# The last chunk's tail in four pieces, its rows written by indexed stores of GpSimd

## What was changed

For the last chunk alone, the copy, the transposes and the add are each done in four pieces of 128 tokens, with one semaphore per step and a bank of its own for each piece. SyncE stores only the first three chunks. GpSimd numbers the 512 output rows at the start (`iota`) and writes the last chunk's rows with four indirect DMAs of 128 rows, one behind each piece's add.

```diff
@@ -59,6 +59,7 @@
     ROUTE = 9
     LAG = 4
     UPR, GR, HLR = 3, 3, 6
+    TAIL = NT
     VLOW = [0, 1, 3, 6, 9, 13, 16, NF - 1]
     GLOW = [f for f in range(NF) if f not in VLOW]
 
@@ -152,6 +153,7 @@
         zd = sb("zd", [P, S])
 
         xn_t = sb("xn_t", [P, S])
+        row_of = sb("row_of", [P, NT], mybir.dt.int32)
         lg = sb("lg", [P, NT, E])
         gt = sb("gt", [P, NT, E, E])
         eq = sb("eq", [P, NT, E, E])
@@ -180,6 +182,7 @@
         T, MID, Y = bank[1], bank[2], bank[7]
         UP = [bank[0], bank[3], bank[4]]
         CB = [bank[5], bank[6]]
+        TAIL_T = [bank[0], bank[3], bank[5], bank[6]]
 
 
         in_ctx, in_rows, in_wkq, in_wv, in_wg, in_ffn, out_stored = sems(
@@ -222,10 +225,13 @@
             "up_done cw_spread gelu_done scaled g_hi_ready v_lo_ready g_lo_ready")
         down_done = sem("down_done")
         y_copied, y_turned, y_added = sems("y_copied y_turned y_added")
+        tail_copied, tail_turned, tail_added = sems("tail_copied tail_turned tail_added")
+        out_scattered, rows_numbered = sems("out_scattered rows_numbered")
 
         block = ctx.enter_context(nc.Block())
 
         x_v = x.rearrange("b (j p) d -> p (b j) d", p=P)
+        out_rows = out.rearrange("b s d -> (b s) d")
         out_v = out.rearrange("b (j p) d -> b p j d", p=P)
 
         @block.sync
@@ -244,10 +250,11 @@
             sp.dma_start(w_down[:, 0:FH, :], W2.rearrange("(h f) d -> f h d", f=P)).then_inc(in_ffn, 16)
             sp.dma_start(w_down[:, FH:NF, :], Wd.rearrange("e (h f) d -> f (e h) d", f=P)).then_inc(in_ffn, 16)
             sp.dma_start(wg_sb[:], Wg).then_inc(in_wg, 16)
-            for c in range(B):
+            for c in range(B - 1):
                 sp.wait_ge(y_added, c + 1)
                 sp.dma_start(out_v[c], y_out[:, c * NT:(c + 1) * NT, :]).then_inc(out_stored, 16)
-            sp.wait_ge(out_stored, 16 * B)
+            sp.wait_ge(out_stored, 16 * (B - 1))
+            sp.wait_ge(out_scattered, 16 * NT)
 
         @block.gpsimd
         def _(pool):
@@ -263,6 +270,7 @@
 
 
             nc.gpsimd.memset(vals_hi[:].bitcast(fp32), 0.0).then_inc(pads_zeroed, 1)
+            nc.gpsimd.iota(row_of[:], pattern=[[P, NT]], base=(B - 1) * S, channel_multiplier=1).then_inc(rows_numbered, 1)
             nc.gpsimd.memset(attn_hi.bitcast(fp32), 0.0).then_inc(pads_zeroed, 1)
             pool.wait_ge(powers_ready, 1)
 
@@ -338,6 +346,11 @@
             with pool.Fori(1, B - 1) as c:
                 chunk(c, None)
             chunk(B - 1, B - 1)
+            pool.wait_ge(rows_numbered, 1)
+            for j in range(NT):
+                pool.wait_ge(tail_added, j + 1)
+                nc.gpsimd.indirect_dma_start(out_rows, bass.IndirectOffsetOnAxis(ap=row_of[:, j:j + 1], axis=0),
+                                             y_out[:, (B - 1) * NT + j, :], None).then_inc(out_scattered, 16)
 
         @block.scalar
         def _(act):
@@ -525,7 +538,10 @@
             with act.Fori(1, B - 1) as c:
                 chunk(c, None)
             chunk(B - 1, B - 1)
-            copy_y(B - 1)
+            act.wait_ge(down_done, NF * B)
+            for i in range(TAIL):
+                part = slice(i * S // TAIL, (i + 1) * S // TAIL)
+                nc.scalar.activation(y_t[:, part], Y[:, part], ACT.Copy).then_inc(tail_copied, 1)
 
         @block.vector
         def _(dve):
@@ -931,7 +947,12 @@
             with dve.Fori(1, B - 1) as c:
                 chunk(c, None)
             chunk(B - 1, B - 1)
-            store(B - 1)
+            for i in range(TAIL):
+                dve.wait_ge(tail_turned, i + 1)
+                own = slice((B - 1) * NT + i * NT // TAIL, (B - 1) * NT + (i + 1) * NT // TAIL)
+                nc.vector.tensor_tensor(y_out[:, own, :], x_tok[:, own, :],
+                                        TAIL_T[i][:, 0:S // TAIL].rearrange("p (j d) -> p j d", d=D),
+                                        ALU.add).then_inc(tail_added, 1)
 
         @block.tensor
         def _(pe):
@@ -1234,7 +1255,12 @@
             with pe.Fori(1, B - 1) as c:
                 chunk(c, None)
             chunk(B - 1, B - 1)
-            turn_y(B - 1)
+            for i in range(TAIL):
+                pe.wait_ge(tail_copied, i + 1)
+                for j in range(NT // TAIL):
+                    at = i * NT // TAIL + j
+                    last = nc.tensor.transpose(TAIL_T[i][:, j * P:(j + 1) * P], y_t[:, at * P:(at + 1) * P], ident[:])
+                last.then_inc(tail_turned, 1)
 
 
 # ---- launch: one core; inputs and outputs as the reference has them ----
```

## What the kernel has to compute

```python
# x: (4, 512, 128), ctx: (4, 77, 128); D = 128, F = 256, E = 8 experts, top 2
x = x + slot_attention(layernorm(x), ctx)      # 3 rounds of attention over ctx, each with a GRU cell
xt = layernorm(x)
probs = softmax(xt @ Wg);  cw = weights of the top 2 experts, normalised, 0 elsewhere
moe    = sum over e of cw[:, e] * (gelu(xt @ Wu[e]) @ Wd[e])
shared = gelu(xt @ W1) @ W2
out = x + shared + moe                         # (4, 512, 128)
```

## The kernel as it stood

| | us |
|---|---|
| median of 3 runs | 269.51 |
| the 3 runs | 269.4, 269.51, 271.34 |
| the profiled execution: its own time | 271.27 |
| the profiled execution: span of the trace | 269.5 |

### One profiled run, no edit

The page is one execution under the profiler, slowest core; times in us unless marked ns, Lnnn a source line. Parts: engine busy times, 40 slices in busy tenths (PEclk is TensorE's granted clock), DMA queues, the critical chain, the costliest instruction groups (busy, mean ns, idle before and its releaser), DMA issues.

```text
span 269.5 us, 3974 instructions
## 1 busy us (share of the span) xinstructions
PE 242.4 (90%) x1180; PEld 188.1 (70%) x1180; DVE 217.1 (81%) x497; ACT 168.2 (62%) x309; POOL 112.8 (42%) x96
## 2 busy tenths in 40 slices
PE   7859998988899888999888898999879999799993
PEld 5646767866777667877666676788657886578872
DVE  4694669898999989899899998978977879755562
ACT  2434667676675767675865657757547585477771
POOL 7453545324552355302115833264421644315650
PEclk9975999999999999999999999999979999799999
DMA  6930000000000000000000000010000100001001
GB/s 190 325 103 4 0 0 1 2 0 0 1 0 0 0 0 0 2 0 0 4 0 1 0 0 4 0 39 0 4 0 0 39 0 0 0 0 40 2 0 39
DMA packets 7934, 5.39 MB, mean 20 GB/s; under 512 B 435, under 2 KB 7407, under 8 KB 7919
## 3 DMA queue, kind: packets, MB, share of 16 engines
q1 hardware_dynamic: 6687, 4.62, 6.0%
q10 hardware_dynamic: 1232, 0.59, 0.8%
HBM read 4.16 MB, written 1.05 MB: 19 GB/s over the span
## 4 chain that ended last, share of the span: by engine, by line
PE 44%; DVE 24%; issue 20%; POOL 7%; ACT 2%; DMA 1%; DVEq 0%; POOLq 0%; ACTq 0%
PE bank L940 9%; PE bank L941 8%; PE bank L942 8%; POOL g_lo L334 6%; DVE fac_hl L705 5%; PE bank L1018 3%; PE bank L1033 3%; DVE work L923 3%; DVE xn_tok L571 2%; PE bank L1059 2%; PE bank L1051 2%; PE bank L976 2%; DMA x_tok<-in_x_dram 1%; PE bank L1043 1%; DVE zd L619 1%
## 5 line engine op out<-in xcount | busy, mean ns | idle before, releaser
L334 POOL TENSOR_TENSOR g_lo<-work,g_hi 128x512 fp32r<-128x512 f32 x40 | 52.5, 1318 | 73.4 <-ACT g_hi L489 73.2
L923 DVE TENSOR_TENSOR work<-work,bank 128x512 f32<-128x512 f32 x64 | 43.7, 683 | 18.3 <-ACT work L515 17.4
L489 ACT ACTIVATE g_hi<-work 128x512 fp32r<-128x512 f32 x72 | 45.3, 629 | 19.4 <-DVE work L923 18.8
L515 ACT ACTIVATE work<-bank 128x512 f32<-128x512 f32 x72 | 42.6, 593 | 20.9 <-PE bank L942 14.8
L285 POOL TENSOR_TENSOR fac<-stat,powers 128x4 f32<-128x4 f32 x12 | 13.7, 1144 | 50.2 <-DVE stat L674 50.2
L940 PE MATMUL bank<-in_lo,w_hi 128*128 128x512 f32 (+1 forms) x72 | 31.4, 436 | 3.2 <-DVE work L923 3.2
L940 PE MATMUL bank<-g_lo,w_hi 128*128 128x512 f32 x72 | 29.7, 412 | 1.8 <-POOL g_lo L334 1.0
L941 PE MATMUL bank<-in_hi,w_lo 128*128 128x512 f32 (+1 forms) x72 | 29.1, 404 | 0.0
L941 PE MATMUL bank<-g_hi,w_lo 128*128 128x512 f32 x72 | 28.9, 401 | 0.0
L942 PE MATMUL bank<-in_hi,w_hi 128*128 128x512 f32 (+1 forms) x72 | 28.9, 401 | 0.0
L942 PE MATMUL bank<-g_hi,w_hi 128*128 128x512 f32 x72 | 28.9, 401 | 0.0
(11 more groups left out here) (154 smaller groups left out, 579.3 us busy)
## 6 DMA issues: line engine op xcount, KB each, us to landing
x_tok<-in_x_dram SPq DMA_DIRECT2D x4, 256.0 KB, 5.0
w_ffn<-in_L_ffn_Wu_dram SPq DMA_DIRECT2D x1, 1024.0 KB, 7.5
out_dram<-h_t SPq DMA_DIRECT2D x4, 256.0 KB, 2.3
w_ffn<-in_L_ffn_W_dram SPq DMA_DIRECT2D x2, 128.0 KB, 6.7
gru_nat<-in_L_xattn_gru_wih_dram ACTq DMA_DIRECT2D x1, 192.0 KB, 3.9
gru_nat<-in_L_xattn_gru_whh_dram ACTq DMA_DIRECT2D x1, 192.0 KB, 4.7
ctx_tok<-in_ctx_dram SPq DMA_DIRECT2D x1, 154.0 KB
wk_nat<-in_L_xattn_Wk_dram ACTq DMA_DIRECT2D x1, 64.0 KB, 3.0
```

The lines of the kernel that those rows point to most:

```text
L334: nc.gpsimd.tensor_tensor(g_lo[:, f % HLR, :], gc[:, f % GR, :], g_hi[:, f % HLR, :].bitcast(fp32), ALU.subtract).then_inc(g_lo_ready, 1)
L489: nc.scalar.activation(g_hi[:, f % HLR, :], src[:, f % GR, :], ACT.Copy).then_inc(g_hi_ready, 1)
L515: nc.scalar.activation(g[:, f % GR, :], UP[f % UPR][:], ACT.Gelu).then_inc(gelu_done, 1)
L923: nc.vector.tensor_tensor(gc[:, f % GR, :], g[:, f % GR, :], CB[e % 2][:], ALU.mult).then_inc(scaled, 1)
```

## Measured

Change in run time: +1.3%.

| | before | after |
|---|---|---|
| median, us | 269.45 (4 runs, 268.98 to 271.34) | 273.44 (4 runs, 272.92 to 273.69) |
| ratio of the times | | 1.0128, 95% interval 1.0087 to 1.0169 |
| the profiled execution: its own time | 271.27 | 273.62 |
| the profiled execution: span of the trace | 269.5 | 271.9 |

What follows compares the result with a forecast made beforehand. The serial tail behind the last matmul was taken to decide: four GpSimd issues from 265.7 to about 270.2 us plus 2.0 landing give 272.2 against 269.2, a 3.0 us loss; taking 2.3 gave 271.8 us, range 269.9 to 274.0.

Steps and rivals of the forecast that it cites:

- The tail is serial, and what it loses the kernel loses: Behind the last chunk's last matmul nothing overlaps: copy 0.61 us, transposes 0.67, add 0.69, then the store, 2.3 to landing.
- The copy, the transposes and the add overlap when cut: Last chunk's arithmetic in four pieces: first added about 0.9 us behind the last matmul, last at about 266.5, 0.3 us earlier.
- An indexed store of GpSimd costs 1.0 to 1.2 us: Last chunk's four stores: GpSimd issues them in series, each working out 128 row addresses, estimated at 1.0 to 1.2 us each.
- The first store goes as soon as the first piece is added, at 265.7 us: Start of GpSimd's series in the tail: issuing begins at 265.7 us, and four stores take until about 270.2.
- The landing was put at 2.0 us behind the end of the last issue: End of the tail: the last store's landing, put at 2.0 us, brings 272.2 us in the trace.
- The size that was taken: Loss for the whole kernel: 2.3 us taken, between 3.0 us and the 0.9 us of cheaper issues; 271.8 us predicted.
- The sum: Tail's terms added: landing at 272.2 us in the trace against the old 269.2, a loss of 3.0 us.
- the case of cheaper issues: GpSimd's four stores in the tail: with issues of 0.6 us the loss would be 0.9 us.
- The old landing that the sum counts from: End of the tail before the change: SyncE's one store, issued at 266.8 us, landed at 269.2 in the trace.
- The way to the other side: Tail's stores: with GpSimd's issue at SyncE's 0.38 us, the fourth lands 0.3 us earlier than before, for 269.2 us.
- The iota hides: At the kernel's start: the iota should fit into GpSimd's idle time; no size given.

## Afterwards

### Why the prediction was right in its direction and its range, and short in its size

The prediction was 271.8 us, within 269.9 to 274.0, and it took "within 1%" to be likelier (0.55) than "slower by over 1%" (0.40). Measured were 273.44 us, a ratio of 1.0128 (1.0087 to 1.0169). The range held; of the two cases the one called less likely is what the ratio shows, though its interval reaches just below 1%.

**The main cause.** The last chunk's rows leave by four indexed stores that GpSimd issues one after another, and each one costs 1.27 us before the next can start: 0.96 us of issue and a gap of 0.30 (1.48 us for the first). The last starts 5.92 us after the first copy of the tail, where the one store of SyncE's queue started after 2.06. With the four stores given to SyncE and all else kept, the kernel took 268.99 us, as fast as before (ratio 0.9981, 0.9947 to 1.0015). With one, two and four of the pieces stored by index the trace ended 4.78, 6.05 and 8.64 us after the first copy, against 4.73 before the change. The 8.64 us add up: 0.99 until the first piece is added, 0.92 until GpSimd's first store starts, 1.48 and twice 1.27 to the start of the last, 2.2 to its landing, and 0.5 to the end of the span.

**The tail is serial, and what it loses the kernel loses: right.** It grew by 3.9 us in the traces and the medians by 4.0.

**The copy, the transposes and the add overlap when cut: right.** The first piece was put at 0.9 us behind the last matmul, and its add ended there after about 1.0. The last add was said to end 0.3 us earlier than before; it ended 0.45 us earlier (1.58 against 2.03 us from the first copy). This gain never reaches the end. The cut arithmetic is still worth having beside indexed stores: with all tokens copied, turned and added in one piece, and the four indexed stores kept, the kernel took 274.02 us, 0.6 us more.

**An indexed store of GpSimd costs 1.0 to 1.2 us: right in kind, a little small.** It is 1.27 us from one start to the next. The reason that was given, 128 row addresses to work out, is not borne out: with 64 rows in each the issue still took 0.89 us. What the form costs is told by plain stores of the same rows from GpSimd, 0.54 us apart: the kernel then took 270.23 us (ratio 1.0004, 0.9966 to 1.0042), and its tail was 1.0 us longer than before the change. So of the 1.27 us, 0.73 are the price of being indexed and 0.54 that of a plain store which GpSimd issues, where SyncE's were 0.45 us apart.

**The first store goes as soon as the first piece is added, at 265.7 us: wrong, and the largest of the terms that were too small.** The prediction let GpSimd start with no delay. It started 0.92 us behind the add. With all tokens added by one instruction the delay was the same 0.92 us, so it is no wait for the other pieces, although the chain of waits of the changed kernel names three adds. With plain stores it was 0.65 us, and with SyncE 0.03 us. What GpSimd does in that time the trace doesn't name, and for the plain stores no run rules out a wait for the later adds.

**The landing was put at 2.0 us behind the end of the last issue: too much.** It took 2.2 us from the start of the issue, 1.24 behind its end. This took back most of the error in the start.

**The size that was taken: wrong.** The sum gave a loss of 3.0 us, and the prediction then took 2.3, for the case of cheaper issues. The sum would have given 272.5 us; the cut in it is nearly half of the 1.6 us by which the time was missed. The rest is the sum's own shortfall of 0.9 us: start 1.0 us, spacing some 0.4 to 0.5, less 0.8 for the landing, and 0.2 us more between landing and the end of the span. (The old landing that the sum counts from, 269.2 us, is 0.1 us more than the 266.8 and 2.3 us of its rows give.)

**The way to the other side,** an issue as cheap as SyncE's 0.38 us, did not occur: it was 0.96 us. Even GpSimd's plain stores take 0.54 us.

**The iota hides: right.** It takes 0.13 us, and behind the zeroing that follows it GpSimd still waits 0.99 us for VectorE; the `ln_r` instruction there starts at 5.81 us in both traces. The timeline of the changed kernel:

```profile
3.80 0.13 POOL L273 IOTA row_of<- 128x4 int32 x1
3.87 0.95 POOL L274 MEMSET g_hi<- 128x1024 f32 x1
5.81 1.05 POOL L280 TENSOR_TENSOR ln_r<-var_e,powers 128x4 f32<-128x4 f32 x1 [0.99 <-DVE var_e L574]
```

The Trainium skill, page "DMA: Bandwidth & Descriptors", section "Anatomy of one DMA — SWDGE (gpsimd) path", gives a DMA of GpSimd as about 2.0 us plus its bytes at 436 GB/s, 2.15 us for 64 KB by estimate. The traces agree for an indexed store, with 2.2 us from the start of its issue to its landing; a plain one took 1.8 us, 0.35 less than that. That section of the Trainium skill calls the making of descriptors small and variable and puts most of the 2 us into the receipt of the last byte. Here the measurement decides otherwise for a series: the first store lands at 265.17 + 2.4 = 267.6 us and the second has started at 266.65, so the landings overlap with the next issue, and the 0.96 us of issue and the gap of 0.30 are what the series pays again with each store.

The Trainium skill, page "Perfetto Trace Analysis", section "DMA Instruction — SWDGE (GPSIMD)", says that the end shown for such an instruction is the end of descriptor making and not that of the transfer. The trace agrees: the last one's bar ends at 270.14 us and its data landed at about 271.4, 2.2 us behind its start.

What stays open: whether the gap of 0.30 us and the 0.9 us ahead of the first store can be hidden by an earlier use of GpSimd's queue, and what one indexed store of all 512 rows would cost. Neither was tried. Nor does the study split the 0.73 us that being indexed costs any further.

### What to carry to other kernels

Price a series of stores by the spacing of their issues on the engine that issues them, plus one landing, and give the store that ends the kernel to the queue with the smallest delay and spacing: here SyncE, 0.03 us behind its add and 0.45 us apart, against 0.92 and 1.27 for indexed stores on GpSimd. Cutting a serial tail into pieces gains only what the slowest stage behind it lets through: 0.45 us of arithmetic was won, while the last store started 3.9 us later. When a profile says that an instruction waited for something later than its own wait, as the three adds here, compare a run in which that later thing is absent before believing it.

### What the runs showed of the hardware that was not expected

- From the end of the instruction that it waits for to the start of its indexed store GpSimd took 0.91 to 0.92 us, in all five traces with indexed stores. Its plain store started after 0.65 us, in one trace, and SyncE's after 0.03 us.
- The first store that GpSimd issues takes longer than the others: 1.17 us against 0.96 indexed, 0.73 against 0.54 plain.
- Halving the rows of an indexed store from 128 to 64 takes only 0.07 us off its 0.96 us of issue.
- One indexed store beside SyncE's three left the time where it was before the change (269.42 against 269.44 us), but it landed last, 0.6 us behind the others, and the tail was 0.42 us longer than with four stores of SyncE.
- How long TensorE stays at the level of 1.2 GHz between about 14 and 28 us goes with where the whole run ends. The mean granted clock of that stretch was 0.63, 0.76 or 0.88 in the traces of the eight kernels, and the first copy of the tail then started at 264.8 to 264.9, at 262.7 to 263.3, or at 262.4 to 262.5 us. A difference of 1 us in the tail is read safely only when it is counted from the tail's own start.
